# Moving the last twelve clips of the down weights to VectorE, four early rstd steps, and the order of loads and stores on SyncE

## The diff under test

Clips 36 to 47 go from GpSimd's list into VectorE's, among the `gate_times_up` of group 1, with a semaphore of their own. On GpSimd `rstd_2(8)` and `rstd_2(9)` go ahead of the first sum of position 1, and 10 to 15 each come a place or more earlier. On SyncE's queue the four `dt_load` go ahead of `t_store(6)`. On ScalarE `ternary_pass(44)` and what follows it goes behind `silu(1, 5, 1)`. At position 6 and 7 the sums are unchanged.

```diff
--- before.py
+++ after.py
@@ -314,7 +314,7 @@
     a_xyz, a_vc, a_sx, a_sy, a_dxyz = (
         sem("a_xyz"), sem("a_vc"), sem("a_sx"), sem("a_sy"), sem("a_dxyz"))
     v_cu, v_hw, v_gs, v_s = sem("v_cu"), sem("v_hw"), sem("v_gs"), sem("v_s")
-    g_wt, g_wd = sem("g_wt"), sem("g_wd")
+    g_wt, g_wd, v_clip = sem("g_wt"), sem("g_wd"), sem("v_clip")
     g_brow, p_ds, v_yp = sem("g_brow"), sem("p_ds"), sem("v_yp")
 
     v_cast, v_one, v_bs, v_bn, g_const, g_ve, g_rstd, g_nm, g_xn, v_xn = (
@@ -607,50 +607,42 @@
             rstd_2(6)
             for kind in WSUM:
                 t_sum(0, kind)
-            rstd_2(7)
+            for i in range(7, 10):
+                rstd_2(i)
             t_sum(1, "t1")
-            rstd_2(8)
+            rstd_2(10)
             t_sum(1, "t2")
-            rstd_2(9)
             t_sum(1, "t3")
-            rstd_2(10)
+            rstd_2(11)
             t_sum(1, "t4")
             ternary_store(28)
-            rstd_2(11)
+            rstd_2(12)
             t_sum(2, "t1")
-            rstd_2(12)
+            rstd_2(13)
             t_sum(2, "t2")
+            rstd_2(14)
             t_sum(2, "t3")
-            rstd_2(13)
+            rstd_2(15)
             t_sum(2, "t4")
-            rstd_2(14)
             for i in range(29, 32):
                 ternary_store(i)
-            rstd_2(15)
             for i in range(32, 36):
                 clip(i)
             for kind in WSUM:
                 t_sum(3, kind)
-            for i in range(36, 39):
-                clip(i)
             t_sum(4, "t1")
             t_sum(4, "t2")
-            clip(39)
             t_sum(4, "t3")
             t_sum(4, "t4")
-            for i in range(40, 43):
-                clip(i)
             t_sum(5, "t1")
-            clip(43)
             t_sum(5, "t2")
             t_sum(5, "t3")
-            clip(44)
             t_sum(5, "t4")
-            for i in range(45, 48):
-                clip(i)
-            for pos in (6, 7):
-                for kind in WSUM:
-                    t_sum(pos, kind, 1)
+            t_sum(6, "t1", 1)
+            for kind in ("t2", "t3", "t4"):
+                t_sum(6, kind, 1)
+            for kind in WSUM:
+                t_sum(7, kind, 1)
             e.wait_ge(v_kq, 16)
             e.wait_ge(v_gs, 8)
             for kind in ("t1", "t2", "t4", "t3"):
@@ -877,9 +869,9 @@
             gu_load(15)
             x2_load(0)
             x2_load(1)
-            t_store(6)
             for i in range(4):
                 dt_load(i)
+            t_store(6)
             t_store(7)
             for w in range(2):
                 for part in "bacd":
@@ -1669,7 +1661,10 @@
             def ternary_pass(i):
                 n = PASS_NO["B", i]
                 w = chunk_of("B", i)[0]
-                e.wait_ge(g_clip, i + 1)
+                if i < 36:
+                    e.wait_ge(g_clip, i + 1)
+                else:
+                    e.wait_ge(v_clip, i - 35)
                 if i >= 36:
                     e.wait_ge(d_g8[i % 4], 16 * ((i - 32) // 4))
                 elif i >= 4:
@@ -2213,14 +2208,14 @@
             silu(1, 4, 3)
             ternary_pass(43)
             silu(1, 5, 0)
-            ternary_pass(44)
             ternary_store(43)
             stage_load(94)
             k_out(3, 1)
             silu(1, 5, 1)
+            ternary_pass(44)
+            silu(1, 5, 2)
             ternary_store(44)
             stage_load(95)
-            silu(1, 5, 2)
             ternary_pass(45)
             k_out(3, 2)
             silu(1, 5, 3)
@@ -2475,6 +2470,14 @@
                 if g >= 1:
                     out, x = h_rounded(cc, hf), x.rearrange("p (a x) -> p a x", a=2)
                 e.tensor_scalar(out=out, in0=x, scalar1=M32, scalar2=None, op0=ALU.subtract).then_inc(v_kq, 1)
+
+            def clip(i):
+                n = PASS_NO["B", i]
+                w = chunk_of("B", i)[0]
+                e.wait_ge(*loaded(n))
+                e.tensor_scalar(out=stg[n % 3][:], in0=stg[n % 3][:], scalar1=wm[:, w:w + 1],
+                                scalar2=wnm[:, w:w + 1], op0=ALU.min, op1=ALU.max
+                                ).then_inc(v_clip, 1)
 
             def gu_sums(g, q):
 
@@ -2861,12 +2864,41 @@
             h_out(0, 3, 1)
             gate_times_up(1, 0, 3)
             gate_times_up(1, 1, 0)
+            clip(36)
             gate_times_up(1, 1, 1)
+            clip(37)
             gate_times_up(1, 1, 2)
             gate_times_up(1, 1, 3)
-            for oc in range(2, 7):
-                for i in range(0, 4):
-                    gate_times_up(1, oc, i)
+            gate_times_up(1, 2, 0)
+            clip(38)
+            gate_times_up(1, 2, 1)
+            gate_times_up(1, 2, 2)
+            clip(39)
+            gate_times_up(1, 2, 3)
+            gate_times_up(1, 3, 0)
+            clip(40)
+            gate_times_up(1, 3, 1)
+            gate_times_up(1, 3, 2)
+            clip(41)
+            gate_times_up(1, 3, 3)
+            gate_times_up(1, 4, 0)
+            clip(42)
+            gate_times_up(1, 4, 1)
+            gate_times_up(1, 4, 2)
+            clip(43)
+            gate_times_up(1, 4, 3)
+            clip(44)
+            gate_times_up(1, 5, 0)
+            gate_times_up(1, 5, 1)
+            clip(45)
+            gate_times_up(1, 5, 2)
+            gate_times_up(1, 5, 3)
+            clip(46)
+            gate_times_up(1, 6, 0)
+            gate_times_up(1, 6, 1)
+            clip(47)
+            gate_times_up(1, 6, 2)
+            gate_times_up(1, 6, 3)
             gate_times_up(1, 7, 0)
             gate_times_up(1, 7, 1)
             gate_times_up(1, 7, 2)
```

## The computation

```python
def _weight_quant(w):
    scale = 1.0 / clip(mean(abs(w)), 1e-05)
    return clip(round(w * scale), -1.0, 1.0) / scale        # three values
def _act_quant(x):
    scale = 127.0 / clip(max(abs(x), axis=-1), 1e-05)
    return clip(round(x * scale), -128.0, 127.0) / scale
def _bitlinear(x, w):
    return einsum('bsi,oi->bso', _act_quant(x), _weight_quant(w))
x = x + attn_top32(layernorm(x))          # 1024 wide, softmax over the 32 largest scores
z = layernorm(x)
gate = silu(_bitlinear(z, w_gate))        # 1024 -> 4096
up = _bitlinear(z, w_up)
x = x + _bitlinear(gate * up, w_down)     # 4096 -> 1024
```

## Where the time went without the edit

| | |
|---|---|
| median of three runs | 1159.21 us (lowest 1158.26) |
| profiled execution | 1158.03 us |
| its span, slowest core | 1156.5 us (other cores from 1144.1) |
| TensorE busy | 1077.9 us, 93% |
| VectorE busy | 719.2 us, 62% |
| ScalarE busy | 631.0 us, 55% |
| GpSimd busy | 399.2 us, 35% |
| 48 clips on GpSimd | 101.0 us, 2106 ns each |
| sums of weights on GpSimd (56 instructions) | 132.8 us |

### One profiled run, no edit

How to read it: one execution, slowest core, us unless ns; L and a number is a source line. 1 busy time by engine, 2 the same in 40 slices (tenths; PEclk the granted TensorE clock), 3 DMA queues, 4 the chain that set the end, 5 groups by cost and what they waited for, 6 DMA issues and landing times.

```text
span 1156.5 us, 17631 instructions; the slowest of 8 cores (1144.1 to 1156.5 us)
## 1 busy us (share of the span) xinstructions
PE 1077.9 (93%) x5608; PEld 504.9 (44%) x5608; DVE 719.2 (62%) x1033; ACT 631.0 (55%) x671; POOL 399.2 (35%) x319
## 2 busy tenths in 40 slices
PE   5897999999999899987599997999999999999998
PEld 2553444444444455433244543444444444444443
DVE  3649927799658898256577633242466765667652
ACT  1475899767566779636368745250454534454300
POOL 0360111466653510326545867906940000000000
PEclk9898999999999999997799999999999999999999
DMA  9999787767887777776556499597645378540753
GB/s 281 326 222 272 243 289 260 247 246 268 277 278 270 262 272 253 269 254 216 189 180 218 126 292 288 163 283 177 198 148 153 110 169 215 145 139 1 165 127 110
DMA packets 114186, 248.66 MB, mean 215 GB/s; under 512 B 57648, under 2 KB 57648, under 8 KB 101808
## 3 DMA queue, kind: packets, MB, share of 16 engines
q1 hardware_dynamic: 93648, 130.05, 37.9%
q0 software_dynamic: 13968, 82.89, 22.4%
q10 hardware_dynamic: 6480, 34.61, 9.4%
HBM read 201.41 MB, written 37.75 MB: 207 GB/s over the span
## 4 chain that ended last, share of the span: by engine, by line
PE 63%; DMA 12%; POOL 7%; issue 7%; DVE 4%; ACT 4%; SPq 2%; ACTq 0%; POOLq 0%; DVEq 0%
PE psC L1183 8%; PE psA L1183 8%; PE psC L1119 6%; PE psC L1264 5%; PE psA L1046 5%; PE psA L1151 5%; PE psA L1264 5%; PE psA L1139 4%; DMA wt<-scr_tu 3%; PE psA L1019 3%; POOL stg L415 3%; DMA xd<-scr_x 2%; PE psA L1057 2%; PE psA L1173 2%; POOL wt L451 2%
## 5 line engine op out<-in xcount | busy, mean ns | idle before, releaser
L451 POOL TENSOR_TENSOR wt<-wt 128x1024 fp8e4<-128x1024 fp8e4 (+1 forms) x56 | 132.8, 2398 | 71.9 <-DMA wt<-scr_tu 70.9
L1139 PE MATMUL psA<-wt,qx 128*128 128x512 fp8e4 x512 | 126.0, 391 | 18.9 <-ACT sg L1752 12.1
L1151 PE MATMUL psA<-wt,qx 128*128 128x512 fp8e4 x512 | 123.8, 385 | 6.0 <-DVE h L2447 6.0
L1046 PE MATMUL psA<-xn_fm,qx 128*128 128x512 bf16 x512 | 115.8, 385 | 10.9 <-ACT S_sb L1659 8.1
L415 POOL TENSOR_SCALAR stg<-stg,wm,wnm 128x2048 f32<-128x2048 f32 x48 | 101.0, 2106 | 53.4 <-DMA stg<-wd_r 26.9
L2447 DVE SCALAR_TENSOR_TENSOR h<-psA,sclu,sg 128x512 f32<-128x512 f32 x64 | 47.8, 749 | 84.3 <-PE psA L1151 73.9
L1666 ACT ACTIVATE stg<-stg 128x2048 f32<-128x2048 f32 x48 | 91.5, 1907 | 12.5 <-DMA stg<-wg_r 11.4
L1752 ACT ACTIVATE sg<-psA,sclg 128x512 f32<-128x512 f32 x64 | 43.7, 685 | 82.9 <-PE psA L1139 76.6
L1139 PEld LDWEIGHTS psA<-wt,qx 128*128 128x128 bf16 x512 | 50.3, 100 | 79.3 <-issue 25.4
L1046 PEld LDWEIGHTS psA<-xn_fm,qx 128*128 128x128 bf16 x512 | 50.1, 99 | 71.6 <-issue 15.4
L1151 PEld LDWEIGHTS psA<-wt,qx 128*128 128x128 bf16 x512 | 50.4, 99 | 68.9 <-issue 12.3
(11 more groups left out here) (210 smaller groups left out, 1942.2 us busy)
## 6 DMA issues: line engine op xcount, KB each, us to landing
stg<-wg_r POOLq DMA_DIRECT2D x32, 1024.0 KB, 7.8
stg<-wu_r POOLq DMA_DIRECT2D x32, 1024.0 KB, 7.0
stg<-wd_r ACTq DMA_DIRECT2D x29, 1024.0 KB, 7.8
wt<-scr_tg SPq DMA_DIRECT2D x32, 512.0 KB, 5.8
wt<-scr_w SPq DMA_DIRECT2D x32, 512.0 KB, 3.9
xs<-x SPq DMA_DIRECT2D x16, 512.0 KB, 16.9
x2r<-x SPq DMA_DIRECT2D x16, 512.0 KB, 6.3
scr_x<-x2r SPq DMA_DIRECT2D x16, 512.0 KB, 5.9
```

Of the source, the lines that this page charges most:

```text
L451: op = e.tensor_tensor(out=unit(8 + k % N_RING)[:, a:z], in0=x[:, a:z], in1=y[:, a:z], op=ALU.subtract, saturate=False)
L1046: mm = e.matmul(ps[:, kk * 512:(kk + 1) * 512], qx[:, t, jc, :], xn_fm[:, jc, ks:ks + 512], start=(jc == 0), stop=(jc == NE - 1))
L1139: mm = e.matmul(psA[cc % 2][:, 0:512], qx[:, c, ic, :], gt[i][:, ic * 512:(ic + 1) * 512], start=(ic == 0), stop=(ic == NE - 1))
L1151: mm = e.matmul(psA[cc % 2][:, 512:1024], qx[:, c, ic, :], ut[i][:, ic * 512:(ic + 1) * 512], start=(ic == 0), stop=(ic == NE - 1))
```

## On the chip

The kernel now needs 1.7% less time.

The changed kernel takes 1139.81 us where the kernel before takes 1159.04 us (medians). The ratio is 0.9827, with a 95% interval from 0.98 to 0.9854: 20 us less, 1.7%. In some executions of every kernel here the cores of one die ran at a lower clock and took longer; the medians in this document are over all executions, the ratios, and the differences in us worked out from them, leave those executions out.

What follows compares the result with a forecast made beforehand. The prediction took TensorE to bound this stretch, held up three times by in-order lists. It summed 18 + 7 + 1 to about 26 to 27 us off 1159.2, so 1132 us, range 1120 to 1148.

Steps and rivals of the forecast that it cites:

- the first two waits: TensorE's waits tied to rstd 8 and rstd 12: together about 18 us saved, after expected new DMA waits.
- Step 1, the first wait: TensorE's wait for a transpose at 528.59, held by rstd 8 behind a sum: 10.3 us saved, plus about 1.8 of low clock.
- Step 2, the second wait: Rstd 12 behind a sum waiting until 558.01 held ScalarE's silu 12.1 us: wait goes, some 2 us low clock too, partly returned.
- A new wait of 3 to 5 us: DMA waits expected twice, since a summed chunk's load cycle takes about 33 us while TensorE needs 28 for two chunks.
- the low clock: Slower gates after TensorE's waits, 3.6 us where 1.8 is normal: about 1.8 and some 2 us saved at the first two.
- Step 3, the third wait: Load at 709.01 behind clip-delayed sums: without clips sums end about 5 us earlier, saving 6 to 8 us including clock.
- Step 4, the harm to VectorE's own work: Twelve clips of about 2 us in VectorE's gaps of 1.4 to 2.7 us between products: 1 to 2 us of harm.
- The strongest rival: Clips on VectorE wait for 1 MB loads, holding products several us twelve times: 1185 us; chance of slower 0.04.
- Step 5, the order of the down loads: Earlier down loads guard the start of the down product: worth 1 to 2 us.

## Looking back

### Why the prediction was right in direction and 6 to 7 us too hopeful

**What was forecast and what came.** The forecast was 1132 us, 26 to 27 us off, in a range of 1120 to 1148; the kernel takes 1139.8 us, 20 us off, or 1.7%. The chance of 0.62 stood on more than 2% faster; what came lies in the class within 2%, which had 0.34. The main cause of the gain is the place of the rstd steps in GpSimd's list (an rstd step is three small instructions of the LayerNorm of one tile, 1 us in all): with that order alone put into the kernel before it was 15.1 us faster (ratio 0.987, 0.9853 to 0.9888). Clips on VectorE together with the earlier down loads, without the rstd order, gave 6.6 us (0.9943, 0.9922 to 0.9964). The two add up to 21.7 us, close to the 20 us measured for all. The forecast's own sum was 18 for the first two waits, 7 for the third and 1 for the rest. That 1 is not covered by its terms: 1 to 2 us of harm to VectorE and 1 to 2 us from the down loads cancel, which leaves 25.

**Step 1, the first wait: right.** The prediction read that TensorE's 12.1 us wait for tile 7's transpose went back to rstd 8, held behind a sum whose weights land at 518.3 us (its statistics were there at 509.01, it ran at 522.37), and that the weights themselves would then be waited for by about 2 us. In the changed kernel rstd 8 runs at 510.91, and TensorE waits 2.1 us for those weights on the slowest core, 1.0 to 3.6 us on the others.

**Step 2, the second wait: right in mechanism, mis-sized.** TensorE waited 12.1 us for ScalarE, which waited for rstd 12 behind the first sum of the next summed chunk (a chunk of weights of which GpSimd makes four sums before its buffer comes free). That wait was gone too, and one of 4.0 to 6.8 us for the next chunk's weights stood in its place on every core. A new wait of 3 to 5 us had been forecast here and another one chunk pair later. The term for both waits was 18 us; with the rstd order alone the whole kernel gained 15.1, and by the mean of its cores only 12.8 us of that had come when TensorE reached the third wait (701.12 us for 713.96). Three things in the trace make the term smaller; only the first was tried by a run. The new wait was up to 6.8 us, because the load that took 8.6 to 11.1 us over the cores before (9.9 on the slowest, issued at 548.09, landed at 558.0) now took 16.5 to 19.5 us beside the 1 MB loads of the down weights; with the bytes of those loads cut to half it took 13.5 us on the slowest core, and the wait was at most 3.3 us. The clips did not lengthen it: with the rstd order alone, the clips still on GpSimd, it took 15.7 to 19.4 us. Second, rstd 13 took over the part of rstd 12: it ran at 562.91, right behind a sum that started at 558.85, and TensorE waited 2.65 and 1.40 us for ScalarE and VectorE. Third, the low clock came back with the waits: the forecast took off 1.8 and 2 us for it, while the first gate (eight matmuls) after the 5.8 us wait again took 3.17 us (1.89 us is what others show). The granted clock from 500 to 600 us rose from 0.85 to 0.95, not to 1.00.

The second of the forecast DMA waits, one chunk pair later, did not come on any core of the changed kernel; a 2.1 us wait for a transpose's input did, on all eight (588.65 on the slowest).

That both waits hang on one list was shown by moving rstd 8 and 9 alone: on one core the first wait fell to 2.5 us, but the second grew to 14.0 us and a wait of 3.6 us for tile 10 appeared; the kernel gained 4.9 us (0.9958, 0.9924 to 0.9992), where the full order gained 15.1.

**Step 3, the third wait: right on most cores, wrong on the slowest.** Without clips in GpSimd's list, the wait for chunk 6's weights was to fall from 6.8 us to almost nothing and to give 6 to 8 us. On seven cores of the changed kernel it is gone, with waits for ScalarE of 0.8 to 3.7 us in sum near it, but on the slowest it is 5.2 us. The step that failed is the term for the moment of the load and its length. Before, the buffer was free at about 702.9 us and the load was issued at 709.01, 6.1 us late. In the changed kernel it was free at 689.7 us (the wait began at 703.48, four tiles of 3.45 us earlier) and the load went out at 692.42, 2.7 us late: 3.4 us gained, not 5. For eight sums in a row now take 18.9 us (from 672.99), where the same eight took 15.8 us before, between the clips (3.97 + 7.90 + 3.97); of the 4.1 us that two clips between them had cost, 3.0 went into longer sums. In the kernel with only the rstd order changed the eight still took 15.8 us, in those with the clips moved 18.9. Then the load took 16.3 us for 14.4, and took back 1.9 more. The profile of the changed kernel shows the two engines side by side:

```profile
672.99 18.88 POOL L451 TENSOR_TENSOR wt<-wt 128x1024 fp8e4<-128x1024 fp8e4 x8 [17.40 <-DMA wt<-scr_tu]
```

```profile
658.09 1.34 DVE L2478 TENSOR_SCALAR stg<-stg,wm,wnm 128x2048 f32<-128x2048 f32 x1
...
674.12 1.96 DVE L2478 TENSOR_SCALAR stg<-stg,wm,wnm 128x2048 f32<-128x2048 f32 x1
...
679.70 1.48 DVE L2478 TENSOR_SCALAR stg<-stg,wm,wnm 128x2048 f32<-128x2048 f32 x1
...
686.61 1.44 DVE L2478 TENSOR_SCALAR stg<-stg,wm,wnm 128x2048 f32<-128x2048 f32 x1
...
690.51 2.45 DVE L2478 TENSOR_SCALAR stg<-stg,wm,wnm 128x2048 f32<-128x2048 f32 x1
...
718.05 3.32 DVE L2478 TENSOR_SCALAR stg<-stg,wm,wnm 128x2048 f32<-128x2048 f32 x1
```

A clip on VectorE takes 1.34 us at 658.09, with no sum running, and 1.44 to 3.32 us where a sum runs. Taken one by one, five of the eight sums take 2.00 us, as before; the three that follow a sum during which a clip had started take 2.99 us (from 674.96, 680.05 and 686.92). The clips end by the sums: over the eight cores 63 clips start while a sum runs, and every one of them ends 1.08 to 1.33 us after that sum does (median 1.08), however long it had stood. The Trainium skill, page "SBUF — State Buffer", section "SBUF: two separate sides", says that VectorE and GpSimd share one pair of ports, which one of the two holds for the whole of an instruction while the other blocks, when VectorE's operation uses both its ports. The trace agrees: the clip that comes during a sum ends a fixed time after it, and the next sum is 1 us longer. No row shows the ports themselves. VectorE's products and maxima beside the same sums keep their 0.75 and 1.22 us.

**Step 4, the harm to VectorE's own work: right in size on average.** The strongest rival was that clips would wait for their 1 MB loads and hold the products behind them, for 1185 us. The rows of the stage buffer for VectorE on the slowest core say otherwise:

```profile
L2478 DVE TENSOR_SCALAR stg<-stg,wm,wnm x12: 1337/1720/3318, 639.8 to 718.1; 128x2048 f32<-128x2048 f32 x12
its engine sat idle before it (us, times) until:
who waited for it (us, times):
  ACT f8x L1672: 9.8, 3
  ACT f8o L1672: 7.1, 4
```

No idle time stands ahead of any of the twelve clips; they had been put late enough for their loads. ScalarE waited for them seven times, 16.9 us in sum. On core 0 that reached TensorE at two places:

```profile
714.22 1.89 PE L1131 MATMUL psA<-wt,qx 128*128 128x512 fp8e4 x8 [1.30 <-ACT sg L1747]
...
722.77 1.89 PE L1131 MATMUL psA<-wt,qx 128*128 128x512 fp8e4 x8 [1.04 <-ACT sg L1747]
```

These are waits of 1.3 and 1.0 us. Ahead of the first, ScalarE had waited 5.24 us for a clip, scaled that buffer from 711.50 and come to its silu only at 713.41. Such waits add up to 0.8 to 3.7 us on seven cores, 1.9 us by the mean of eight, and no core of the kernel before has them here. The forecast had 1 to 2 us for this.

**Step 5, the order of the down loads: it takes away larger waits than forecast, but its share of the time is not settled.** The forecast gave it 1 to 2 us. With the clips moved but this order left as before, the down product waited 1.8 to 5.6 us for its weights on each core and the whole was not measurably faster (0.9982, 0.9946 to 1.0017). With both, seven cores had no such wait and the kernel was 6.6 us faster. With the changed kernel's loads alone put back behind the stores, the waits were 1.4 to 2.8 us and the ratio 0.9854 (0.9834 to 0.9875) for 0.9827. The order without the clips was not tried. The lists give the reason: the four loads stand behind the stores of chunk 6's sums, and so behind the sums. With the clips moved alone they were issued 7.7 us before the product's first matmul (742.06 for 749.8), in the kernel before 12.7 us (740.93 for 753.6), and in the changed kernel, ahead of the stores, 9.6 us on its slowest core (728.65 for 738.2) and 11 us on core 0. That a kernel with this order and one without it differ in time is likely but not shown, since in both pairs the intervals overlap; the waits are shown.

**What stays open.** On the other seven cores of the changed kernel the sums of chunk 6 began 7.9 to 12.2 us after its load was issued, on the slowest 16.3 us, and that is most of its 5.2 us wait. Why this load is slower on one core than on the others was not tried. It decides only part of the time: the next slowest core ended 2.4 us earlier (1135.9 for 1138.3), and in two further executions other cores were the slowest, at 1135.0 and 1138.2 us.

### What to carry to other kernels

In a list that runs in order, look for small steps that other engines need and that stand behind a long wait of no concern to them: three instructions of 1 us in all, behind a sum that waited 17.3 us for its weights, held the matmuls for 12.1 us. Move the whole run of such steps, not the first: moving two of the eight gave 4.9 us and moving all gave 15.1, since the next one in the list becomes the holder. And when a stage gets faster, follow the buffers: its loads come nearer to other loads (8.6 to 11.1 us became 16.5 to 19.5), and what was loaded just in time for the old pace comes late for the new one.

### What the runs showed of the hardware that was not expected

- Moving twelve clips from GpSimd (2.05 us each) to VectorE made some of GpSimd's sums longer, 2.99 us each for 2.00, so that eight of them took 18.9 us for 15.8. Every sum from 600 us on that took more than 2.5 us, in this kernel and the one before, ran beside a clip or beside VectorE's rounding; there are 4 to 7 of them a core before and 9 to 12 after. Free time on an engine does not say that work put there is free for its neighbour.
- A load of 1 MB in two halves on SyncE's queue took 8.6 to 11.1 us in the kernel before and 16.5 to 19.5 us in the changed one, issued 2 to 14 us earlier and with the same bytes. With the bytes of the 1 MB loads beside it halved it took 12.4 to 15.1 us on the six cores that waited for it, so what else is in flight makes a good part of the difference.
